# Five chained attention and expert blocks on one core: the order of the units comes from two written sequences

### What does this kernel compute?

```python
x = x + tanh(g_xattn[0]) * L0_xattn(layernorm(x), ctx)      # wide block: 16 heads of 64, keys and values from ctx
x = x + tanh(g_ffn[0]) * L0_ffn(layernorm(x))               # block 2: grouped attention (16 heads of 16), then
                                                            #   8 experts with a capacity, top 2, and two rmsnorms
x = x + tanh(g_xattn[1]) * L1_xattn(ctx, ctx, layernorm(x)) # block 3: masked, 16 heads of 16, queries from layernorm(x)
x = x + tanh(g_ffn[1]) * L1_ffn(layernorm(x))               # block 4: attention, plus 8 dense experts mixed by top 2
```

### Which lines change?

`weave` no longer chooses: it takes the next step of the stream that the next digit names. `TURNS_1` orders the wide block and block 2 (streams 0 to 7), `TURNS_3` orders the mix of the experts' results and blocks 3 and 4. Scores, values and, in the wide block, the projections of values are streams of their own; before, one stream alternated scores and values. The `Pace` model has new durations and rules, and decides the PSUM slots and, by its gaps, the number of warming matmuls. Three smaller edits: the last pair's sums of exponentials are added on VectorE in place of GpSimd, the last 14 VectorE instructions of `ranks` are a unit `shares` of their own, and the output nobody reads of the masked maxima rotates through three buffers in place of two halves of one.

```diff
+TURNS_1 = (
+    "33333332333333333333333233330030331103033113003130311130003113003111332233334300031333113003033113030331113000"
+    "31130031113343324322300031303113003111300031333100311300311133432334330003133311300031303113003113300331130031"
...
+TURNS_3 = (
+    "00333333333333333333333333333333333333333133301323132331332313231323313323133231332313233133233213031332332133"
+    "13323133233133231332313323133233231333133233231102313323313323213310332331332313332313323133231332331332332130"
...
-def weave(streams, pace, slack):
-
-    while any(s.step for s in streams):
-        ready = [(pace.wish(s.step), s) for s in streams if s.step]
-        ready = [(at, s) for at, s in ready if at is not None]
-        first = max(min(at for at, s in ready), pace.pe)
-        min((s for at, s in ready if at <= first + slack), key=Stream.progress).take(pace)
+def weave(streams, pace, turns):
+
+    steps = [next(items, None) for items in streams]
+    for n in map(int, turns):
+        pace.accept(steps[n])
+        steps[n] = next(streams[n], None)
...
     def accept(self, step):
...
         if step.pe:
+            turned = self.pe + (DIVIDE if step.parts[0] != self.parts else 0.0)
+            at = max(at, turned)
             if self.spare and at - self.pe >= WARM_FROM:
                 self.spare(at - self.pe)
...
+    def wide_scores():
+        for b, p in product(range(B), range(PAIRS)):
+            s, before = p % 2, pair_at(b, p, -1)
...
+            for k in range(NKT):
+                unit = ("scorea", b, p, k)
...
+                behind = (b, p, k - 3) if k >= 3 else (*before, NKT + k - 3) if before else None
+                yield Step(1.1, (("sc", 1.03),) + (((adds, 2.4 if adds == "po" else 1.2),) if k else ()) +
+                           ((("po", 1.3),) if scatter else ()), 1,
+                           (("rowa", b, p),) + ((("pva", *behind),) if behind else ()) + (summed if k >= 2 else ()), unit, (2, 2), mark=0)
...
+    def wide_values():
+        for b, p in product(range(B), range(PAIRS)):
...
+            for k in range(NKT):
+                unit = ("pva", b, p, k)
+                yield Step(0.88, (("sc", 0.6),) if k == NKT - 1 else (), 0,
+                           (("scorea", b, p, k), ("vproj", b, p, 1)) + (summed if k == NKT - 1 else ()), unit, (-2, -2))
...
+    def slim_scores(blk, b, g):
+        tiles = NKT if blk == 3 else QT
+        expo, before = {2: expo_2, 3: expo_3, 4: expo_4}[blk], group_at(b, g, -1)
...
+            behind = (b, g, k - 2) if k >= 2 else (*before, tiles + k - 2) if before else None
...
-    weave([Stream(wide_main(), 220.9), Stream(wide_prep(), 150.9, MADE_1), Stream(wide_output(), 21.6, OUT_1),
-           Stream(each_batch(two_made), 21.9, MADE_2), Stream(each_batch(two_used), 43.4, USED_2)], pace, SLACK_1)
+    weave([wide_scores(), wide_values(), wide_values_made(), wide_prep(), wide_output(), each_batch(two_made), all_scores(2),
+           each_batch(two_used)], pace, TURNS_1)
...
-    weave([Stream(mixes(), 1.0, 9.0), Stream(each_batch(three_used), 151.8), Stream(three_made(), 59.4, MADE_3),
-           Stream(each_batch(four_made), 33.6, MADE_4), Stream(each_batch(four_used), 37.2, USED_4),
-           Stream(each_batch(four_experts), 31.3, EXPERTS_4)], pace, SLACK_3)
+    weave([mixes(), all_scores(3), each_batch(three_used), three_made(), each_batch(four_made), all_scores(4),
+           each_batch(four_used), each_batch(four_experts)], pace, TURNS_3)
...
-        max_junk = rest[:, :].bitcast(BF16)
+        max_junk = (rest[:, 0:S // 2].bitcast(BF16)[:, 0:CHUNK], rest[:, S // 2:S].bitcast(BF16)[:, 0:CHUNK],
+                    half(slim, 15267, CHUNK))
...
-                    past.wait_ge(*at("pool", "scorea", b, p, NKT - 1))
+                    past.wait_ge(*at("vector" if added_fast(("scorea", b, p)) else "pool", "scorea", b, p, NKT - 1))
```

More of the change, by code:

```diff
@@ L147, with __init__ @@
 class Step:
-    def __init__(self, pe=0.0, use=(), slots=0, needs=(), name=None, early=0.0, mark=None, late=0.0, gap=0.0):
+    def __init__(self, pe=0.0, use=(), slots=0, needs=(), name=None, parts=(1, 1), first=None, second=0.0, mark=None, late=0.0):
         self.pe, self.use, self.slots, self.needs, self.name = pe, use, slots, needs, name
-        self.early, self.mark, self.late, self.gap = early, mark, late, gap
+        self.parts, self.first, self.second, self.mark, self.late = parts, first, second, mark, late
@@ L157 @@
 class Pace:
     def __init__(self):
-        self.pe = 0.0
+        self.pe, self.parts = 0.0, 1
         self.lane = {"ve": 0.0, "sc": 0.0, "po": 0.0}
@@ L164, in __init__, with accept @@
         self.done, self.picked, self.spare = {}, [], None
[L166 to L170, removed]
-        if step.slots:
[L172 to L183, removed]
+    def accept(self, step):
+        at = max([0.0] + [self.done[unit] for unit in step.needs])
+        self.picked = sorted(range(RING), key=lambda i: self.ring[i])[:step.slots]
+        if step.slots:
+            at = max(at, self.ring[self.picked[0]])
+        end = at
         if step.pe:
+            turned = self.pe + (DIVIDE if step.parts[0] != self.parts else 0.0)
+            at = max(at, turned)
             if self.spare and at - self.pe >= WARM_FROM:
                 self.spare(at - self.pe)
-            self.pe = end
+            end = at + step.pe
+            if step.slots == 2:
+                end += max(0.0, self.ring[self.picked[1]] - at - step.second)
+            self.pe, self.parts = end, step.parts[1]
         last, marked = end, end
-        self.picked = sorted(range(RING), key=lambda i: self.ring[i])[:step.slots]
         for i, (lane, time) in enumerate(step.use):
-            ready = last + HOP - (step.early if i == 0 else 0.0) if i == 0 or lane != step.use[i - 1][0] else last
+            if i == 0:
+                ready = (end if step.first is None else at + step.first) + HOP
+            else:
+                ready = last if lane == step.use[i - 1][0] else last + HOP
+            if i == 1 and step.slots == 2:
+                ready = max(ready, end + HOP)
             last = self.lane[lane] = max(self.lane[lane], ready) + time
@@ L249, with added_fast @@
 LANES = ("tensor", "scalar", "vector", "pool")
+def added_fast(unit):
+    return unit[1:3] == (B - 1, PAIRS - 1)
 def counted(unit):
     t, s, v, p = COUNTS[unit[0]] if unit[0] in COUNTS else (0, 0, 0, 0)
-    if unit[0] == "scorea" and unit[3] == 0:
-        p = 0
+    if unit[0] == "scorea":
+        p, v = int(unit[3] > 0 and not added_fast(unit)), int(unit[3] > 0 and added_fast(unit))
     if unit[0] in ("kproj", "vproj") and unit[3] == 1:
@@ L308, in build_order @@
                             "neg3", "neg4", "q3", "b4")}
-    pair_free, wo_free, k_free, va_free, neg_free = ([(), ()] for _ in range(5))
+    wo_free, k_free, va_free, neg_free = ([(), ()] for _ in range(4))
     k3_free, v3_free, k4_free = ([(), ()] for _ in range(3))
@@ L385, in wide_prep, with wide_values_made @@
                 emit(on(("nega", b, p), *free["col_a"]))
-                yield Step(0.3, (("sc", 0.55),), 1, (("nega", b, p),), ("rowa", b, p))
+                yield Step(0.25, (("sc", 0.6),), 1, (("nega", b, p),), ("rowa", b, p))
                 unit = emit(on(in_slot(("rowa", b, p), "scalar"), *neg_free[s]))
                 free["col_a"] = (("tensor", unit),)
-    def wide_main():
+    def wide_values_made():
         for b, p in product(range(B), range(PAIRS)):
-            s, before, two_on = p % 2, pair_at(b, p, -1), pair_at(b, p, 2)
-            yield Step(needs=(("rowa", b, p),))
+            s, before, two_on = p % 2, pair_at(b, p, -2), pair_at(b, p, 2)
+            gate = (("pva", *before, NKT - 1),) if before else ()
+            for j in range(2):
+                yield Step(3.45 if j == 0 else 2.2, (("sc", 1.03),), 1, (("qproj", b, p),) + gate, ("vproj", b, p, j))
+                unit = emit(on(in_slot(("vproj", b, p, j), "scalar"), *va_free[s]))
@@ L405, in wide_main @@
-            pv_left = free["pv_a"]
[L406 to L424, removed]
+            adds = "ve" if added_fast(("scorea", b, p)) else "po"
@@ new lines, in wide_scores @@
+            for k in range(NKT):
+                unit = ("scorea", b, p, k)
+                scatter = adds == "ve" if b == B - 1 and p >= PAIRS - 2 else bool(k)
+                scatter = scatter and bool(scatters)
+                behind = (b, p, k - 3) if k >= 3 else (*before, NKT + k - 3) if before else None
+                yield Step(1.1, (("sc", 1.03),) + (((adds, 2.4 if adds == "po" else 1.2),) if k else ()) +
+                           ((("po", 1.3),) if scatter else ()), 1,
+                           (("rowa", b, p),) + ((("pva", *behind),) if behind else ()) + (summed if k >= 2 else ()), unit, (2, 2), mark=0)
+                in_slot(unit, "scalar")
+                i = expo_a.take()
+                plan.slot[unit], plan.slot_free[unit] = i, expo_a.free[i]
```

(82 more changed lines are left out.)

140 lines of the change are left out of this document (75 added, 65 removed).

### What did one profiled run look like?

How to read it: one execution, slowest core, us unless ns; L and a number is a source line. 1 busy time by engine, 2 the same in 40 slices (tenths; PEclk the granted TensorE clock), 3 DMA queues, 4 the chain that set the end, 5 groups by cost and what they waited for, 6 DMA issues and landing times.

```text
span 3737.4 us, 45922 instructions
## 1 busy us (share of the span) xinstructions
PE 3476.6 (93%) x18650; PEld 1472.4 (39%) x18650; DVE 2048.1 (55%) x4302; ACT 1444.3 (39%) x1645; POOL 983.9 (26%) x481
## 2 busy tenths in 40 slices
PE   7999999989999989999788979889997899999998
PEld 3444434434443434434235722234222342234352
DVE  4444466465555556555452067766767557755444
ACT  3333444434444334443242105533442434443513
POOL 3655354455545455363600010000000000000000
PEclk9999999999999999999998989999997999999999
DMA  3000000000000000000113311201110011001000
GB/s 148 12 12 30 12 6 12 8 32 19 7 12 3 33 18 12 12 3 8 48 57 106 123 35 34 81 23 40 42 32 18 15 45 37 17 15 41 6 12 6
DMA packets 68253, 114.95 MB, mean 31 GB/s; under 512 B 4849, under 2 KB 49545, under 8 KB 67530
## 3 DMA queue, kind: packets, MB, share of 16 engines
q1 hardware_dynamic: 62666, 97.08, 8.2%
q0 software_dynamic: 5376, 14.95, 1.8%
HBM read 101.79 MB, written 16.78 MB: 32 GB/s over the span
## 4 chain that ended last, share of the span: by engine, by line
PE 84%; DVE 8%; ACT 3%; POOL 2%; issue 1%; SPq 1%; DMA 1%; DVEq 0%; ACTq 0%; POOLq 0%
PE ring L1228 12%; PE pv L1122 10%; PE ring L1111 9%; PE pv L1249 8%; PE ring L1189 3%; PE ring L1221 3%; PE ring L1092 3%; PE ring L1234 3%; PE ring L1108 3%; PE ring L1069 3%; PE ring L1083 3%; PE ring L1084 2%; PE ring L1070 2%; DVE slim L1638 2%; PE ring L1137 2%; PE ring L1263 2%
## 5 line engine op out<-in xcount | busy, mean ns | idle before, releaser
L1494 POOL TENSOR_TENSOR wide<-wide 124x1024 f32<-124x1024 f32 (+1 forms) x352 | 828.6, 2354 | 264.3 <-ACT wide L1390 252.2
L1397 ACT ACTIVATE wide<-ring 124x1024 f32<-124x1024 f32 (+2 forms) x544 | 531.5, 1024 | 562.0 <-PE ring L1228 557.2
L1628 DVE CUSTOM_DVE_ANT_0 rest<-ring,slim 128x401 bf16<-128x401 f32 x1024 | 550.4, 577 | 192.4 <-PE ring L1189 159.6
L1390 ACT ACTIVATE wide<-ring 124x1024 f32<-124x1024 f32 (+1 forms) x416 | 426.3, 1026 | 561.6 <-PE ring L1111 549.2
L1613 DVE TENSOR_REDUCE max_a<-ring 128x2 f32<-128x802 f32 x512 | 507.8, 995 | 231.9 <-PE ring L1092 231.4
L1122 PE MATMUL pv<-wide 124*64 124x512 f32 (+1 forms) x1664 | 453.8, 625 | 19.5 <-ACT wide L1390 19.5
L1111 PE MATMUL ring<-wide 64*124 64x512 f32 (+1 forms) x1664 | 430.1, 595 | 0.0
L1228 PE MATMUL ring<-slim 32*128 32x512 f32 x2176 | 396.1, 645 | 7.0 <-DVE slim L1653 3.8
L1638 DVE TENSOR_REDUCE slim<-ring 128x2 f32<-128x1024 f32 x256 | 307.8, 1222 | 169.4 <-PE ring L1201 166.0
L1464 POOL DMA_DIRECT2D slim<-in_ctx_k x16 | 8.7, 545 | 1019.5 <-PE ring L1189 588.6
L1491 POOL TENSOR_TENSOR wide<-wide 124x1024 f32<-124x1024 f32 x32 | 75.3, 2353 | 645.9 <-PE pv L1122 448.1
(11 more groups left out here) (236 smaller groups left out, 4216.4 us busy)
## 6 DMA issues: line engine op xcount, KB each, us to landing
slim<-in_ctx_k SPq DMA_DIRECT2D x16, 800.5 KB, 4.4
wide<-in_w_pair SPq DMA_DIRECT2D x32, 384.0 KB, 3.1
slim<-in_ctx_v SPq DMA_DIRECT2D x16, 744.0 KB
wide<-in_w SPq DMA_DIRECT2D x16, 512.0 KB, 4.8
wide<-in_we SPq DMA_DIRECT2D x16, 512.0 KB, 3.7
wide<-in_ctxT SPq DMA_DIRECT2D x4, 1601.0 KB, 7.4
slim<-in_ctx_k POOLq DMA_DIRECT2D x16, 400.2 KB, 4.8
wide<-padded_x SPq DMA_DIRECT2D x8, 640.0 KB, 4.8
```

Of the source, the lines that this page charges most:

```text
L1390: sc.activation(exps_a[0:kn, slot_of[unit], :], slot[0:kn, :], ACT.Exp, scale=WIDE ** -0.5).then_inc(scalar_done, 1)
L1397: sc.activation((exps_2 if blk == 2 else exps_34)[0:kn, first + 2 * i:first + 2 * i + 2, :].rearrange("p h n -> p (h n)"), ring_t[0:kn, ba ...
L1494: po.tensor_tensor(sums[0:kn, :], sums[0:kn, :], view, ALU.add).then_inc(pool_done, 1)
L1628: ve.tensor_tensor_reduce(out=max_junk[:, i * S:i * S + CHUNK], in0=slot[:, i * BANK:i * BANK + CHUNK], in1=maskQ_sb[:, q, CTX_CHUNKS[c]:C ...
```

### What were the times without the change?

| | before |
|---|---|
| time, median of 3 | 3741.57 us |
| time of the profiled execution | 3739.54 us |
| its span | 3737.4 us |
| TensorE busy | 3476.6 us (93%) |
| VectorE busy | 2048.1 us (55%) |
| ScalarE busy | 1444.3 us (39%) |
| GpSimd busy | 983.9 us (26%) |
| chain that ended last | PE 84%, DVE 8%, ACT 3%, POOL 2% |
| granted TensorE clock, mean | 0.965 of full speed |

### What happened to the run time?

Run time went down by 7.0%.

| | before | after |
|---|---|---|
| time, median of 4 | 3742.09 us | 3478.22 us |
| range | 3733.61 to 3743.68 us | 3474.96 to 3479.19 us |
| ratio | | 0.9298 (95% interval 0.9281 to 0.9314) |
| time of the profiled execution | 3739.54 us | 3479.19 us |

The account below looks back on a forecast made before the run. The prediction took TensorE, busy 93% of the span, to bound the kernel. From 3742 us it took 55 for turns, 5 for the masked block, 45 for gaps and 15 for the clock: about 3620 us, range 3540 to 3710.

Parts of the forecast that it names:

- Wide stage, scores and values in groups: Wide block: two or three score tiles, then as many value tiles, remove about 1.2 turns per tile, about 55 us.
- The rival, grouped tiles starved by three buffers: Grouped scores wait for ScalarE and GpSimd's additions: 105 us over some 350 groups, about 3790 us; chance of slower 0.08.
- Last stage: the step that failed: First and last stages: of 212 us of TensorE idle time a third, 65 us, goes through better order.
- new waits: Waits that the new order adds, 20 us, set against the 65 us of idle time expected to go.
- The short stages between, forecast to stay: Expert stage between the first and last stages: waits are on DMA, so its time stays.
- The masked block gains little: Masked block: with only two buffers it gains little from fewer turns, perhaps 5 us.
- The third junk buffer: VectorE's maxima: a third junk buffer shortens them; no size of its own was given.
- The clock: First and last stages, granted clock 0.98 and 0.96: fewer gaps give some of that back, 15 us.

### Why the direction was right and the size less than half

**The main cause.** The written sequences placed the same steps so that TensorE waits less and changes layout less. With the old order put back in the last stage alone (blocks 3 and 4) the kernel took 3630 us instead of 3478, 152 us more; with the old order put back in the first stage alone 3556 us, 78 us more. If the two add up, as no run tried, they are 230 of the 264 us. The last stage gained 165 us in all, so some 13 of them are not the order's. There the third junk buffer works: with the old buffer alone the changed kernel took 3499 us, 21 us more. The remaining 20 us or so lie ahead of the last stage, in small edits that no run took apart.

**Wide stage, scores and values in groups: 55 us forecast, 51 measured.** The forecast read 0.1 to 0.15 us per turn between row-split score matmuls and column-split value matmuls, out of start times (0.86 against 1.01 us for four matmuls of the same columns). The wide stage has 412 fewer changes of layout (matmuls that use another share of the array than the one before), and its working time, without idle time, stalls, warming and clock, fell by 51 us. Strict alternation put back alone cost 76 us: 47 us of work for 334 changes (0.14 us each), and 29 us of idle time that the forecast had not connected with grouping: a value tile then follows its exponential too closely, and waits for ScalarE ahead of the values rose from 3.5 to 18.7 us.

**The rival, grouped tiles starved by three buffers: did not happen.** Waits of the wide value matmuls for exponentials fell from 19.5 us to 3.5 with grouping. Alternation gives a value tile one step of distance from its score tile, groups of two or three give it more.

**Last stage: the step that failed.** The forecast took the recorded idle time of the two long stages (94 and 118 us) for all that better placing could win, gave it a third, 65 us, less 20 for new waits, and added 15 us for the clock. Measured, from start to start of matmuls, the last stage alone gave 165 us: 63 us of idle time (112 to 49), 60 us of stalls inside score tiles (100 to 40), 21 us of warming matmuls (65 to 44) and 28 us of clock (46 to 18), with work 7 us up. The wide stage gave 25 us of idle time more, so that idle time alone fell by 88 us where 45 were forecast. Stalls and warming were never in the sum, because the page counts them as busy. A stall is the wait in the middle of a score tile for its second PSUM slot: the same eight matmuls took 1.14 or 1.89 us before, and the whole difference stood in TensorE's 93%. Warming is 120 fewer matmuls whose only task was to fill waits. To read the 93% as work, with the 212 us of recorded gaps as all there was to win, was the mistake; start-to-start times of one group would have shown it. The Trainium skill's page Perfetto Trace Analysis, section Identifying the Most-Contended Engine, says that matmul occupancy is not a good measure of how close TensorE is to its limit; this case's trace agrees, with busy time that fell by 168 us for the same work and 120 warming matmuls fewer. The short stages between, forecast to stay, gained 16 us.

**"The masked block gains little" was right for turns and wrong as an estimate of the block.** Changes of layout in the last stage went from 1405 to 1396. What changed is what stands next to what. Before, two maxima stood right between a value tile and the next score tile in 131 of block 3's 208 score tiles; after, in 38. A score tile needs two of three ring slots, so with two maxima still being read by VectorE it stops half way. The second slot had last served the maxima two units ahead in 163 of the 272 score tiles of blocks 3 and 4 before, and in 75 after. Of the 272 score tiles, 176 were held up by more than 0.3 us before, and 60 after.

**What those waits were.** With VectorE's maxima in blocks 3 and 4 cut to 100 columns, the old order gained 112 us and the new one 19, and the distance between them fell from 152 to 59 us. So about 93 us of the order's gain in the last stage were waits for VectorE to drain maxima, 82 of them stalls inside score tiles: 122 us with the old order and 40 with the new, and 18 and 19 with short maxima. The other 59 us are idle time, warming and clock in chains that do not go through the length of the maxima. Which steps' placing makes them stays open: with only block 4's places put back the kernel took 3743 us, with only the order inside the blocks put back 3770, both far above the 3630 of the old order in full, so neither half can be given a share.

**The third junk buffer: right in kind, not priced.** The forecast named it without a number. Between adjacent pairs of maxima VectorE needed 0.72 us from start to start and now needs 0.53; putting the old buffer back cost 21 us, and the stalls in score tiles rose by 20 (40 to 60).

**The clock: 15 us forecast, 28 measured.** The granted clock has two levels in these records, 1.0 and 0.5 of full speed (2.4 and 1.2 GHz), and the low one mostly follows idle stretches. The longest low stretch before the change began at 2845 us, among pairs of maxima that started 1.22 us apart; of its 37 us TensorE idled 21. The last stage went from 0.96 to 0.98 as its idle time fell by 63 us, and to 0.91 with each half of the old order, which had some 200 us of idle time. By the Trainium skill's page TensorE: Matmul & The Clock Gate, Part 1, the default state is the throttled one and activity releases it; the trace agrees, with that stretch of 37 us, which ended when matmuls stood close behind one another again. At 0.5 the loss was worked out as half of what was held there: 72 us before in the two long stages, 44 after.

### What carries over to other kernels?

Before forecasting what a new order can win, take one repeated group of the engine that is "busy" and compare its start-to-start times: a spread (1.14 against 1.89 us) is waiting that the busy share hides, and warming work is waiting too. Take the group's shortest time as its work, or the measure counts pauses that no order removes. A tile that needs two of three PSUM slots should not stand right behind two short units whose slots another engine drains. Group matmuls of one array layout, and judge an interleaving as a whole: swapping half of one good order for half of another cost more here than either.

### What did the runs show of the hardware?

- A change of layout on the array, as between row-split and column-split matmuls, costs TensorE 0.12 to 0.14 us (51 us for 412 of them, 47 us for 334), though it leaves no recorded gap. A wide value tile held the engine 1.01 us alone and 0.91 us in a group of three.
- A wait between two matmuls of one group can stand in the profile as busy time. Four heads' score matmuls run side by side on the array's rows; when the second two are held back, the first two cover the wait: eight matmuls of 512 columns took 1.89 us instead of 1.14 with no idle time ahead of any.
- Idle time is dearer than it looks: with only block 4's places put back, the last stage had 154 us more idle time than in the changed kernel (203 against 49) and lost another 92 us to the lower clock (110 against 18).
